# Expert mixture of an audio tower: the first matrix loaded per tile and used as the stationary operand, the hidden rows no longer transposed

## The chip, the cores and the metric

The kernel runs on one core of a Trainium2 chip. The metric is the time of one execution on the device, in microseconds (us). The engines are TensorE (PE for its matrix multiplications, PEld for its weight loads), VectorE (DVE), ScalarE (ACT), GpSimd (POOL) and SyncE (SP), which only issues DMAs here. All data are 32-bit floats. In the trace one such multiplication stands as two weight loads and two passes over the moving operand, a transposition as one of each.

## The reference, cut to what matters

An audio tower turns 32 clips into 125 tokens each (4000 tokens of width 192) and sends them through an attention layer, an attention layer with a mixture of experts, a third attention layer and a last feed-forward stage. Only the mixture is changed:

```python
def _moe(x, Wrouter, W1, W2):            # x: 4000 tokens x 192, 8 experts, 2 per token
    logits = xf @ Wrouter
    topk_w, topk_idx = jax.lax.top_k(logits, 2)
    topk_w = jax.nn.softmax(topk_w, axis=-1)
    we = zeros((N, E)).at[arange(N)[:, None], topk_idx].add(topk_w)
    for W1e, W2e, we_e in zip(W1, W2, we.T):          # W1e: 192 x 768, W2e: 768 x 192
        h = jax.nn.gelu(xf @ W1e, approximate=False)
        out += we_e[:, None] * (h @ W2e)
```

## The kernel before, in words

The kernel doesn't run every expert on every token. During the second attention layer POOL scatters each token's normalized row twice into a table in device memory, `routed`, sorted by expert; each expert's part is padded to full tiles of 128 rows. That gives 70 tiles (`TILES`), and two small integer tables, `tab`, tell of each tile where its rows start and which expert it has. After the mixture POOL gathers the results from `expert_out` for the third layer.

The mixture is a software pipeline over the 70 tiles, in a loop of two tiles (`par` 0 and 1). Every engine has its own instruction stream, and semaphores order them. For tile t, TensorE does in this order (function `tile`, lines 555 to 576):

- `hidden(1 - par, 0, e)` (547 to 553): the first half of the hidden rows of tile t+1. The stationary operand is the turned tile `xsT` (96 x 128, twice, as the 192 inputs are split 96 + 96), the moving operand is 384 columns of the expert's first matrix, which lies with all 8 experts in `region1` (`m1a`, `m1b`); the expert's number comes from a register.
- `turn_rows` (538 to 542): the rows of tile t+2, as loaded, are transposed into PSUM bank 0, 96 + 96 columns.
- six transpositions of the activated rows `act1` of tile t (566) into PSUM banks 5 and 6, after ACT's gelu (`s_gel`).
- `hidden(1 - par, 1, e)`: the second half for tile t+1.
- six multiplications with the second matrix, `m2` (574, all experts in `region2`), 192 columns each, into bank 7, once DVE has copied the transposed activated rows (`s_gtc`).

The hidden rows of two tiles have banks of their own (1 and 2, 3 and 4), so gelu has a whole tile's time. All multiplications go through the helper `mm`, line 594. ACT does one gelu of 128 x 768 per tile (1284). DVE scales and shifts the two turned halves (1698, 1700), copies the 128 x 768 transposed activated rows out of PSUM (1707), and copies the 128 x 192 result (1711). SP loads the rows of tile t+4 (`load_tile`, 485, 96 KB) after `s_mt` and stores the result of tile t (501, 96 KB) after `s_ys`. Both go to one hardware queue.

Outside the loop, SP loads `m1a` and `m1b` early (467, 468) after the set-up signal `s_set`; before the first tile it writes eight blocks of zeros (477) and waits for all scatters (481); after the mixture it loads the weights of the last stage, `a1` and `f` into `region1` and `a2` into `region2` (512 to 514).

Of the kernel before, what the change touches and what calls it, by code (L numbers as in the profile page):

```python
# [30 lines left out]
D = 192  # L31
# [6 lines left out]
FF = 768  # L38
# [82 lines left out]
def build(nc, A, out):  # L121
    cols, ncols = const_columns()
    with ExitStack() as ctx:
# [14 lines left out]
        region1 = sb("region1", [128, 2 * E * FF])  # L138
# [105 lines left out]
        act1T = region3[:, M0 + 2432:M0 + 3968].rearrange("p (b x) -> p b x", b=2)  # L244
        ys = region3[:, M0 + 3968:M0 + 4352].rearrange("p (b d) -> p b d", b=2)
        m1a = region1[0:DA, 0:E * FF]
        m1b = region1[0:DB, E * FF:2 * E * FF]
# [27 lines left out]
        BQ, BK, LN_A, LN_B, HSC, ROUT_A, ROUT_B, ANC = 0, 6, 12, 16, 20, 26, 34, 42  # L275
# [9 lines left out]
        s_m1 = sem("mixture_w1_loaded")  # L285
# [85 lines left out]
        s_mt = sem("tile_transposed_in_psum")  # L371
        s_mtc = sem("tile_transposed_in_sbuf")
        s_m1p = sem("expert_hidden_in_psum")
        s_gel = sem("expert_gelu_ready")
        s_gt = sem("expert_gelu_transposed_in_psum")
        s_gtc = sem("expert_gelu_transposed_in_sbuf")
# [73 lines left out]
        def _(sp):  # L450
# [7 lines left out]
            sp.dma_start(colsm[:, 0:42], A["cols"]).then_inc(s_cols, 16)  # L458
# [8 lines left out]
            sp.dma_start(m1a, A["m1a"]).then_inc(s_m1, 16)  # L467
            sp.dma_start(m1b, A["m1b"]).then_inc(s_m1, 16)
# [10 lines left out]
            sp.wait_ge(s_tab, 1)  # L479
            for k in range(2 * NB):  # L480
                sp.wait_ge(s_scat[k], 16 * GROUPS)
# [12 lines left out]
            sp.dma_start(w_l2, A["w2"]).then_inc(s_w2, 16)  # L494
            with sp.Fori(0, TILES // 2) as i:
                for par in range(2):

                    sp.wait_ge(s_mt, 2 * i + par + AHEAD + 1)
# [5 lines left out]
            for par in range(2):  # L504
                sp.wait_ge(s_ld[par], 16 * (TILES + LOADED) // 2)

# [5 lines left out]
            sp.dma_start(region1[:, 0:7680], A["a1"]).then_inc(s_f1, 16)  # L512
            sp.dma_start(region1[:, 7680:7680 + 2 * FF + FJ * D], A["f"]).then_inc(s_f1, 16)
# [19 lines left out]
        def mixture_tensor(pe, mm):  # L533
            pe.wait_ge(s_m1, 32)
# [1587 lines left out]
```

## Time and profile before

| | |
|---|---|
| three runs | 1833.13 us median (1832.59 to 1833.47) |
| the profiled execution, whole | 1832.43 us |
| its span, first to last instruction | 1830.5 us |
| TensorE busy / weight loads / VectorE / ScalarE / GpSimd | 95% / 74% / 48% / 36% / 21% of the span |
| the mixture's 70 tiles | about 937 to 1334 us of the span |

A row of a timeline gives the start and length of a run of like instructions on one engine, with their number. Passes of TensorE overlap at their ends, so the length of a single pass (0.27 us and more) is not what it costs. Its cost is the distance from start to start.

### The profile page before, as it was taken

The page shows a single profiled execution, that of the slowest core. Times are in us where ns is not written, and L with a number is a line of the kernel's source. Part 1 is how long each engine was busy: PE and PEld are TensorE (multiplying, and loading weights), DVE is VectorE, ACT ScalarE, POOL GpSimd, SP SyncE. Part 2 cuts the span into 40 slices and gives each one's busy share as a digit, 9 for nine tenths or more (in the row PEclk, how much of TensorE's full clock was granted, in tenths as well). Part 3 has the DMA queues.
Part 4 walks back from the last instruction along what each step waited for, and adds up shares of the span by engine and source line. Part 5 has one row for each costly group of instructions (what it writes and reads, how often), then busy time and mean ns, then how long its engine had stood idle before and what let it go on. Part 6 is the DMA issues. An engine that isn't in the chain of part 4 may idle for free.

```text
span 1830.5 us, 38688 instructions
## 1 busy us (share of the span) xinstructions
PE 1734.6 (95%) x14794; PEld 1358.7 (74%) x14795; DVE 885.9 (48%) x2252; ACT 650.5 (36%) x1860; POOL 385.6 (21%) x433
## 2 busy tenths in 40 slices
PE   3889999999999999999889999999978999989998
PEld 1478888888888788888657777777746777756776
DVE  1345555555555577777643333333314666642312
ACT  1245555555555444444212222222202333323221
POOL 0010110111011237664520000000053445202110
PEclk9999999999999999999989999999987999989997
DMA  9100000000000200010121111111152011000000
GB/s 233 26 1 1 1 1 1 1 2 1 1 1 1 105 2 19 19 32 24 31 78 34 37 34 34 34 37 34 36 194 59 19 36 26 12 9 19 16 24 4
DMA packets 41355, 58.80 MB, mean 32 GB/s; under 512 B 12627, under 2 KB 36864, under 8 KB 39968
## 3 DMA queue, kind: packets, MB, share of 16 engines
q1 hardware_dynamic: 28932, 44.43, 8.3%
q0 software_dynamic: 12288, 12.44, 2.8%
q8 instruction: 101, 1.65, 0.4%
q14 instruction: 34, 0.28, 0.0%
HBM read 39.67 MB, written 16.88 MB: 31 GB/s over the span
## 4 chain that ended last, share of the span: by engine, by line
PE 84%; POOL 5%; issue 5%; DVE 3%; DMA 2%; ACT 1%; SPq 0%; POOLq 0%; ACTq 0%; DVEq 0%
PE ps L594 75%; PE ps L693 3%; PE ps L566 3%; DMA region<-in_wo 1%; POOL routed_rows L1935 1%; POOL rstd L1889 1%; DVE region L1544 1%; PE ps L801 1%; DVE stats L1375 0%; PE ps L541 0%; POOL region L1914 0%; PE ps L848 0%; PE ps L542 0%; PE ps L930 0%; POOL xn L1904 0%
## 5 line engine op out<-in xcount | busy, mean ns | idle before, releaser
L594 PE MATMUL ps<-region 32*125 32x125 f32 (+8 forms) x7712 | 828.0, 314 | 12.6 <-ACT region L1144 3.7
L594 PEld LDWEIGHTS ps<-region 32*125 32x125 f32 (+7 forms) x7712 | 621.6, 169 | 178.9 <-issue 104.0
L594 PE MATMUL ps<-xTa,region 96*128 96x125 f32 (+2 forms) x1120 | 270.1, 324 | 3.3 <-DVE region L1807 1.7
L594 PE MATMUL ps<-xTb,region 96*128 96x125 f32 (+2 forms) x1120 | 252.9, 308 | 0.0
L594 PEld LDWEIGHTS ps<-xTa,region 96*128 96x128 f32 (+1 forms) x1120 | 171.3, 190 | 54.8 <-issue 43.0
L594 PEld LDWEIGHTS ps<-xTb,region 96*128 96x128 f32 (+1 forms) x1120 | 176.2, 192 | 23.1 <-issue 23.1
L1888 POOL TENSOR_TENSOR rstd<-mv,cst 125x4 f32<-125x4 f32 x48 | 9.5, 197 | 768.9 <-DVE mv L1379 756.9
L1284 ACT ACTIVATE region<-ps 128x768 f32<-128x768 f32 x70 | 56.7, 810 | 298.0 <-PE ps L594 298.0
L1144 ACT ACTIVATE region<-ps,mneg 125x125 f32<-125x125 f32 x384 | 135.0, 385 | 5.8 <-DVE mneg L1425 5.8
L408 POOL TENSOR_TENSOR nudge<-cst 1x1 f32<-1x1 f32 x102 | 18.6, 183 | 534.3 <-DMA expert_rows<-region 406.3
L1151 ACT COPY region<-ps 125x375 f32<-125x375 f32 x128 | 54.2, 475 | 179.9 <-PE ps L693 179.9
L1711 DVE COPY region<-ps 128x192 f32<-128x192 f32 x70 | 25.0, 358 | 170.7 <-PE ps L594 170.7
L1417 DVE TENSOR_TENSOR region<-ps,rows 125x384 f32<-125x384 f32 x64 | 35.7, 558 | 123.3 <-PE ps L594 123.3
L1144 ACT ACTIVATION_READ_ACCUMULATOR region<-ps,mneg 125x1 f32 x384 | 86.6, 226 | 0.0
L1914 POOL DMA_INDIRECT region<-expert_rows,idy x64 | 78.3, 1223 | 19.1 <-issue 19.1
L594 PE MATMUL ps<-xTa,w_l 96*128 96x125 f32 x384 | 79.8, 289 | 1.8 <-ACT xTb L1175 1.8
L1135 ACT ACTIVATE region<-ps,colsm 128x125 f32<-128x125 f32 x192 | 56.1, 364 | 61.0 <-PE ps L594 60.9
L1431 DVE TENSOR_TENSOR region<-region,rsum 125x375 f32<-125x375 f32 x128 | 73.4, 574 | 4.4
L1698 DVE TENSOR_SCALAR region<-ps,colsm 96x128 f32<-96x128 f32 x72 | 29.2, 406 | 94.7 <-PE ps L542 94.7
L594 PE MATMUL ps<-xTb,w_l 96*128 96x125 f32 x384 | 74.2, 275 | 0.0
L1302 ACT ACTIVATE region<-ps,region 128x500 f32<-128x500 f32 x48 | 32.5, 677 | 113.6 <-PE ps L594 113.6
L594 PE MATMUL ps<-region,cst 125*32 125x125 f32 (+1 forms) x1664 | 72.8, 274 | 0.0
(226 smaller groups left out, 2490.3 us busy)
## 6 DMA issues: line engine op xcount, KB each, us to landing
region<-routed_rows SPq DMA_DIRECT2D x74, 96.0 KB, 1.9
expert_rows<-region SPq DMA_DIRECT2D x70, 96.0 KB, 1.7
region<-in_m SPq DMA_DIRECT2D x1, 4608.0 KB, 13.6
region<-in_a SPq DMA_DIRECT2D x1, 3840.0 KB
region<-in_a SPq DMA_DIRECT2D x1, 2880.0 KB, 23.9
out<-region SPq DMA_DIRECT2D x8, 357.0 KB
region<-in_m1a SPq DMA_DIRECT2D x1, 2304.0 KB, 22.8
region<-in_m1b SPq DMA_DIRECT2D x1, 2304.0 KB, 32.8
```

Of the source, the lines that this page charges most:

```text
L566: last = nc.tensor.transpose(ps[:, 5 + j // 3, (j % 3) * 128:(j % 3 + 1) * 128], act1[:, par, j * 128:(j + 1) * 128], ident)
L594: return nc.tensor.matmul(o, lhsT, rhs, start=first, stop=last)
L693: last = nc.tensor.transpose(ps[0:T, 4 + k, m * T:(m + 1) * T], P0[0:T, s % 2, k, m, :], ident[0:T, 0:T])
L1135: last = nc.scalar.activation(QT0[:, s % 2, m, :], ps[:, fill_bank("q", s), m * T:(m + 1) * T], ACT.Identity, bias=column(BQ + 3 * (s % 2) ...
L1144: last = nc.scalar.activation(P0[0:T, s % 2, k, m, :], ps[0:T, k, m * T:(m + 1) * T], ACT.Exp, bias=mneg[0:T, s % 2, h:h + 1], scale=0.125 ...
L1151: nc.scalar.copy(PT0[0:T, k, :, :].rearrange("p m t -> p (m t)"), ps[0:T, 4 + k, 0:3 * T]).then_inc(c_tc, 1)
L1284: nc.scalar.activation(act1[:, par, :].rearrange("p (k x) -> p k x", k=2), ps[:, 1 + 2 * par:3 + 2 * par, 0:384], ACT.Gelu).then_inc(s_gel, 1)
L1302: nc.scalar.activation(actF[:, j, :], ps[:, j % 2, 0:GT], ACT.Gelu, bias=b1c[:, j:j + 1]).then_inc(s_fg, 1)
L1417: V.tensor_tensor(V0[0:T, s % 2, :], ps[0:T, fill_bank("v", s), 0:384], rows[0:T, c:c + 384], ALU.add).then_inc(c_ve, 1)
L1431: V.tensor_tensor(P0[0:T, s % 2, k, :, :], P0[0:T, s % 2, k, :, :], r.unsqueeze(2).to_broadcast([T, 3, T]), ALU.mult).then_inc(c_n, 1)
L1698: V.tensor_scalar(xsT[0:DA, par, 0:128], ps[0:DA, 0, 0:128], column(LN_A + 2, 1, DA), column(LN_A + 3, 1, DA), ALU.mult, ALU.add)
L1914: G.indirect_dma_start(out=got[0:T, k, b, :], out_offset=None, in_=expert_out, in_offset=bass.IndirectOffsetOnAxis(ap=idy[0:T, k, b:b + 1] ...
```

## The change

The first matrix of a tile's expert is loaded per tile from device memory (576 KB) into one of two buffers, two tiles ahead. It becomes the stationary operand, in six column blocks of 128. The 192 inputs are split into 128 + 64; the 64-row parts of two column blocks lie one above the other (partitions 0 to 63 and 64 to 127), and the turned rows' last 64 are copied to the upper partitions too. The hidden rows come out already turned, 128 columns in each of PSUM banks 0 to 5, so the six transpositions and DVE's copy of them are gone. There is one set of hidden banks instead of two. The last stage's `a1` and `f` take the place of `m1a` and `m1b` in the early loads.

```diff
-        m1a = region1[0:DA, 0:E * FF]
-        m1b = region1[0:DB, E * FF:2 * E * FF]
+        m1 = region1[:, 10368:10368 + 2 * 1152].rearrange("p (b x) -> p b x", b=2)
...
             sp.wait_ge(s_set, 1)
-            sp.dma_start(m1a, A["m1a"]).then_inc(s_m1, 16)
-            sp.dma_start(m1b, A["m1b"]).then_inc(s_m1, 16)
+            sp.dma_start(region1[:, 0:7680], A["a1"]).then_inc(s_f1, 16)
+            sp.dma_start(region1[:, 7680:7680 + 2 * FF + FJ * D], A["f"]).then_inc(s_f1, 16)
...
             sp.wait_ge(s_pad, 16 * E)
             sp.wait_ge(s_tab, 1)
+            def load_w1(t, par):
+                e = sp.value_load(tab[0:1, 1, bass.ds(t, 1)], min_val=0, max_val=E - 1)
+                sp.dma_start(m1[:, par, :], A["m1"][bass.ds(e * 128, 128), :]).then_inc(s_m1[par], 16)
+            load_w1(0, 0)
+            load_w1(1, 1)
             for k in range(2 * NB):
                 sp.wait_ge(s_scat[k], 16 * GROUPS)
...
             sp.dma_start(w_l2, A["w2"]).then_inc(s_w2, 16)
+            sp.wait_ge(s_m1p, 1)
+            load_w1(2, 0)
             with sp.Fori(0, TILES // 2) as i:
                 for par in range(2):
+                    sp.wait_ge(s_m1p, 2 * i + par + 2)
+                    load_w1(2 * i + par + 3, 1 - par)
                     sp.wait_ge(s_mt, 2 * i + par + AHEAD + 1)
...
-            sp.dma_start(region1[:, 0:7680], A["a1"]).then_inc(s_f1, 16)
-            sp.dma_start(region1[:, 7680:7680 + 2 * FF + FJ * D], A["f"]).then_inc(s_f1, 16)
             sp.dma_start(a2, A["a2"]).then_inc(s_f2, 16)
...
             def turn_rows(par, i):
                 pe.wait_ge(s_ld[par], 16 * (i + 1))
-                nc.tensor.transpose(ps[0:DA, 0, 0:128], xs[:, par, 0:DA], ident)
-                nc.tensor.transpose(ps[0:DB, 0, 128:256], xs[:, par, DA:D], ident).then_inc(s_mt, 1)
+                nc.tensor.transpose(ps[:, 6, 0:128], xs[:, par, 0:128], ident)
+                nc.tensor.transpose(ps[0:64, 6, 128:256], xs[:, par, 128:D], ident).then_inc(s_mt, 1)
...
-            def hidden(par, half, e):
-                o = ps[:, 1 + 2 * par + half, 0:384]
-                mm(o, xsT[0:DA, par, 0:128], m1a[:, bass.ds(e * FF + half * 384, 384)], True, False)
-                last = mm(o, xsT[0:DB, par, 128:256], m1b[:, bass.ds(e * FF + half * 384, 384)], False, True)
-                if half:
-                    last.then_inc(s_m1p, 1)
+            def hidden(par, i):
+                pe.wait_ge(s_m1[par], 16 * (i + 1))
+                for j in range(FJ):
+                    mm(ps[:, j, 0:128], m1[:, par, j * 128:(j + 1) * 128], xsT[:, par, 0:128], True, False)
+                for j in range(FJ):
+                    p, c = 64 * (j % 2), FF + 128 * (j // 2)
+                    last = mm(ps[:, j, 0:128], m1[p:p + 64, par, c:c + 128], xsT[p:p + 64, par, 128:256], False, True)
+                last.then_inc(s_m1p, 1)
 
             def tile(i, par):
                 t = 2 * i + par
-                e = expert_of(t + 1)
                 pe.wait_ge(s_mtc, t + 2)
-                wait(pe, s_gel, t)
-                hidden(1 - par, 0, e)
+                pe.wait_ge(s_gel, t + 1)
+                hidden(1 - par, i + par)
                 turn_rows(par, i + 1)
-                pe.wait_ge(s_gel, t + 1)
-                wait(pe, s_gtc, t)
-                for j in range(FJ):
-                    last = nc.tensor.transpose(ps[:, 5 + j // 3, (j % 3) * 128:(j % 3 + 1) * 128],
-                                               act1[:, par, j * 128:(j + 1) * 128], ident)
-                last.then_inc(s_gt, 1)
-                hidden(1 - par, 1, e)
                 e = expert_of(t)
-                pe.wait_ge(s_gtc, t + 1)
                 wait(pe, s_ys, t)
                 for j in range(FJ):
-                    last = mm(ps[:, 7, 0:D], act1T[:, par, j * 128:(j + 1) * 128],
+                    last = mm(ps[:, 7, 0:D], act1[:, par, j * 128:(j + 1) * 128],
                               m2[:, bass.ds(e * (FJ * D) + j * D, D)], j == 0, j == FJ - 1)
                 last.then_inc(s_m2p, 1)
...
-                nc.scalar.activation(act1[:, par, :].rearrange("p (k x) -> p k x", k=2),
-                                     ps[:, 1 + 2 * par:3 + 2 * par, 0:384], ACT.Gelu).then_inc(s_gel, 1)
+                nc.scalar.activation(act1[:, par, :].rearrange("p (j x) -> p j x", j=FJ),
+                                     ps[:, 0:FJ, 0:128], ACT.Gelu).then_inc(s_gel, 1)
...
                 def turned(t, par):
                     dve.wait_ge(s_mt, t + 1)
-                    V.tensor_scalar(xsT[0:DA, par, 0:128], ps[0:DA, 0, 0:128], column(LN_A + 2, 1, DA),
-                                    column(LN_A + 3, 1, DA), ALU.mult, ALU.add)
-                    V.tensor_scalar(xsT[0:DB, par, 128:256], ps[0:DB, 0, 128:256], column(LN_B + 2, 1, DB),
-                                    column(LN_B + 3, 1, DB), ALU.mult, ALU.add).then_inc(s_mtc, 1)
+                    V.tensor_scalar(xsT[0:64, par, 128:256], ps[0:64, 6, 128:256], column(LN_T + 2, 1, 64),
+                                    column(LN_T + 3, 1, 64), ALU.mult, ALU.add).then_inc(s_mlo, 1)
+                    V.tensor_scalar(xsT[:, par, 0:128], ps[:, 6, 0:128], column(LN_T), column(LN_T + 1),
+                                    ALU.mult, ALU.add)
+                    dve.wait_ge(s_mlo, t + 1)
+                    V.tensor_copy(xsT[64:128, par, 128:256], xsT[0:64, par, 128:256]).then_inc(s_mtc, 1)
                 def tile(i, par):
                     t = 2 * i + par
                     turned(t + AHEAD, par)
-                    dve.wait_ge(s_gt, t + 1)
-                    V.tensor_copy(act1T[:, par, :].rearrange("p (k x) -> p k x", k=2),
-                                  ps[:, 5:7, 0:384]).then_inc(s_gtc, 1)
                     dve.wait_ge(s_m2p, t + 1)
```

## Rows read from the trace of the kernel before

**Rows 1.** The page: busy time by engine, and the last chain by line.

```profile
PE 1734.6 (95%) x14794; PEld 1358.7 (74%) x14795; DVE 885.9 (48%) x2252; ACT 650.5 (36%) x1860; POOL 385.6 (21%) x433
...
PE ps L594 75%; PE ps L693 3%; PE ps L566 3%; DMA region<-in_wo 1%; POOL routed_rows L1935 1%; POOL rstd L1889 1%; DVE region L1544 1%; PE ps L801 1%; DVE stats L1375 0%; PE ps L541 0%; POOL region L1914 0%; PE ps L848 0%; PE ps L542 0%; PE ps L930 0%; POOL xn L1904 0%
```

**Rows 2.** Windows: length, busy time by engine, granted clock, DMA share, GB/s.

```profile
931.40:941.60 10.20, 6.09 (x12) 3.15 (x13) 4.16 (x13) 0.00 (x0) 0.00 (x0) 0.50 0.40 116
943.16:1329.93 386.77, 386.77 (x1933) 288.70 (x1932) 135.77 (x276) 99.52 (x103) 0.00 (x0) 1.00 0.12 35
```

**Rows 3.** Timeline of TensorE, one tile: start, length, line, tiles, form, number.

```profile
1004.69 0.27 PE L541 MATMUL ps<-cst,region 128*96 128x128 f32 x1
...
1004.91 0.82 PE L566 MATMUL ps<-cst,region 128*128 128x128 f32 x6
...
1010.41 0.27 PE L541 MATMUL ps<-cst,region 128*96 128x128 f32 x1
```

**Rows 4.** Timeline of the other engines in the same tile.

```profile
1005.11 0.41 DVE L1698 TENSOR_SCALAR region<-ps,colsm 96x128 f32<-96x128 f32 x1 [1.06 <-PE ps L542]
...
1005.76 0.96 DVE L1707 COPY region<-ps 128x768 f32<-128x768 f32 x1
1005.91 0.34 SPq L485 DMA_DIRECT2D region<-routed_rows  x1
...
1007.06 0.81 ACT L1284 ACTIVATE region<-ps 128x768 f32<-128x768 f32 x1 [3.41 <-PE ps L594]
...
1009.11 0.36 DVE L1711 COPY region<-ps 128x192 f32<-128x192 f32 x1 [2.39 <-PE ps L594]
```

**Rows 5.** TensorE timeline: mixture passes of 192 and 384 columns, first-layer passes of 125.

```profile
1007.12 1.79 PE L594 MATMUL ps<-region 128*128 x10
...
1009.45 1.13 PE L594 MATMUL ps<-region 96*128 x3
...
300.80 0.39 PE L594 MATMUL ps<-xTb,region 96*128 96x125 f32 x2
...
301.69 0.39 PE L594 MATMUL ps<-xTb,region 96*128 96x125 f32 x2
301.92 0.33 PE L594 MATMUL ps<-region 128*125 128x192 f32 x1
```

**Rows 6.** TensorE timeline, first layer: 64-row pairs between full-height passes.

```profile
304.52 0.81 PE L594 MATMUL ps<-region,xTb 96*125 96x384 f32 x2
305.25 0.92 PE L594 MATMUL ps<-region 64*125 64x125 f32 x12
306.10 0.37 PE L693 MATMUL ps<-cst,region 125*125 125x125 f32 x1
```

**Rows 7.** TensorE timeline, third layer: 64-column passes behind 128-column ones.

```profile
1444.12 0.38 PE L972 MATMUL ps<-cst,region 125*128 125x125 f32 x2
1444.43 0.43 PE L594 MATMUL ps<-xTa,region 96*64 96x125 f32 x2
1444.69 0.38 PE L594 MATMUL ps<-xTb,region 96*64 96x125 f32 x2
1445.01 0.50 PE L594 MATMUL ps<-region 32*125 32x125 f32 x8
```

**Rows 8.** Waits, 960 to 1300 us: sum, times, longest.

```profile
PEld ps L594 <- issue: 34.1, 91, 0.5
```

**Rows 9.** Timelines of the mixture's first hidden rows and of its last result.

```profile
936.80 6.52 PE L594 MATMUL ps<-region 96*128 x12 [0.38 <-issue]
...
1334.36 0.36 DVE L1711 COPY region<-ps 128x192 f32<-128x192 f32 x1 [2.39 <-PE ps L594]
```

**Rows 10.** DMA issues: KB each, us from issue to landing.

```profile
region<-routed_rows SPq DMA_DIRECT2D x74, 96.0 KB, 1.9
...
region<-in_wo SPq DMA_DIRECT2D x1, 576.0 KB, 24.6
...
region<-in_w SPq DMA_DIRECT2D x1, 768.0 KB, 4.4
```

More of the change, by code:

```diff
@@ L137, in build @@
         rows = sb("rows", [128, 2 * D + 768])
-        region1 = sb("region1", [128, 2 * E * FF])
+        region1 = sb("region1", [128, 7680 + 2 * FF + FJ * D + 2 * 1152])
         region2 = sb("region2", [128, E * FJ * D])
@@ L243, in build @@
         act1 = region3[:, M0 + 896:M0 + 2432].rearrange("p (b x) -> p b x", b=2)
-        act1T = region3[:, M0 + 2432:M0 + 3968].rearrange("p (b x) -> p b x", b=2)
         ys = region3[:, M0 + 3968:M0 + 4352].rearrange("p (b d) -> p b d", b=2)
-        m1a = region1[0:DA, 0:E * FF]
-        m1b = region1[0:DB, E * FF:2 * E * FF]
+        m1 = region1[:, 10368:10368 + 2 * 1152].rearrange("p (b x) -> p b x", b=2)
         m2 = region2[:, :]
@@ L273, in column @@
             return colsm[0:p, a:a + n]
-        BQ, BK, LN_A, LN_B, HSC, ROUT_A, ROUT_B, ANC = 0, 6, 12, 16, 20, 26, 34, 42
+        BQ, BK, LN_A, LN_B, HSC, ROUT_A, ROUT_B, LN_T, ANC = 0, 6, 12, 16, 20, 26, 34, 42, 46
         s_const = sem("consts_loaded")
@@ L284, in build @@
         s_w2 = sem("layer2_weights_loaded")
-        s_m1 = sem("mixture_w1_loaded")
+        s_m1 = [sem(f"tile_w1_loaded_{k}") for k in range(2)]
         s_m2 = sem("mixture_w2_loaded")
@@ L371, in build @@
         s_mt = sem("tile_transposed_in_psum")
+        s_mlo = sem("tile_low_rows_in_sbuf")
         s_mtc = sem("tile_transposed_in_sbuf")
@@ L374, in build @@
         s_gel = sem("expert_gelu_ready")
-        s_gt = sem("expert_gelu_transposed_in_psum")
-        s_gtc = sem("expert_gelu_transposed_in_sbuf")
         s_m2p = sem("expert_out_in_psum")
@@ L457, in _ @@
             sp.dma_start(rows[:, :], A["rows"].partition_broadcast(128)).then_inc(s_cols, 16)
-            sp.dma_start(colsm[:, 0:42], A["cols"]).then_inc(s_cols, 16)
+            sp.dma_start(colsm[:, 0:46], A["cols"]).then_inc(s_cols, 16)
             sp.dma_start(region1[:, 0:384], A["reat"]).then_inc(s_reat, 16)
@@ L505, in _ @@
                 sp.wait_ge(s_ld[par], 16 * (TILES + LOADED) // 2)
+                sp.wait_ge(s_m1[par], 16 * ((TILES + 4 - par) // 2))
             sp.wait_ge(s_m2p, TILES)
@@ L533, in mixture_tensor @@
         def mixture_tensor(pe, mm):
-            pe.wait_ge(s_m1, 32)
             pe.wait_ge(s_m2, 16)
@@ L580, in mixture_tensor @@
             turn_rows(1, 0)
-            e = expert_of(0)
-            hidden(0, 0, e)
-            hidden(0, 1, e)
+            hidden(0, 0)
             tile(0, 0)
@@ L1048, in _ @@
             pe.wait_ge(s_gel, TILES)
-            pe.wait_ge(s_gtc, TILES)
             pe.wait_ge(s_ys, TILES)
@@ L2064, in lay_out @@
     d["rows"] = np.concatenate([f["L0_tok_b_proj"], f["L0_attn_b_out"], bqkv[1536:]])[None]
-    cols = np.zeros((128, 42), np.float32)
+    cols = np.zeros((128, 46), np.float32)
     for k in range(2):
@@ L2069, in lay_out @@
     cols[:DA, 12:16], cols[:DB, 16:20] = ln[:DA], ln[DA:]
+    cols[:, 42:44], cols[:64, 44:46] = ln[:128, 2:4], ln[128:, 2:4]
     cols[:DA, 26:34], cols[:DB, 34:42] = f["L0_ffn_Wrouter"][:DA], f["L0_ffn_Wrouter"][DA:]
@@ L2091, in lay_out @@
     w = f["L0_ffn_W1"].transpose(1, 0, 2).reshape(D, E * FF)
-    d["m1a"], d["m1b"] = w[:DA], w[DA:]
+    w = w.reshape(D, E, FF // 256, 2, 128)
+    d["m1"] = np.concatenate([w[:128].transpose(1, 0, 2, 3, 4).reshape(E, 128, FF),
+                              w[128:].transpose(1, 3, 0, 2, 4).reshape(E, 128, FF // 2)], 2).reshape(E * 128, 1152)
     d["m2"] = f["L0_ffn_W2"].reshape(E, FJ, 128, D).transpose(2, 0, 1, 3).reshape(128, E * FJ * D)
```

## The prediction, as put on record

> **What bounds the kernel now.** The page comes first: TensorE is busy for 95% of the span, and three quarters of the chain that ended last lie on the line of its multiplications [rows 1]. The windows put the mixture's steady part, from the transposition of tile 0's iteration to that of tile 69's, at 386.77 us without any idle time of TensorE and at the full granted clock, 1.00 (2.4 GHz), with the DMA engines 12% busy [rows 2]. The waits of that stretch show the same from the other side: TensorE's multiplications lose time only to their own issue, 34.1 us in 91 places [rows 8]. So the mixture is as long as TensorE's queue: 386.77 / 69 = 5.605 us per tile, and one tile from the middle of it took 5.72 us [rows 3].
>
> What that is made of comes from start to start distances. A pass costs, by its moving columns: 192 columns (1.79 - 0.33) / 9 = 0.162 us, 125 columns under 128 stationary ones (301.69 - 300.80) / 8 = 0.111 us [rows 5] (0.33 is the length of a single pass of 192), 384 columns 1.13 for three less 0.81 for two, 0.32 us [rows 5, 6]; a transposition (0.82 - 0.27) / 5 = 0.11 us [rows 3]. A tile now has 2 + 6 transpositions (0.88), eight passes of 384 (2.57) and twelve of 192 (1.95): 5.40 us. The other 0.20 us are waits and weight loads that weren't ahead.
>
> **The change on TensorE.** *Removed*: six transpositions, 0.66 us, and eight passes of 384, 2.57 us. *Added*: 24 passes of 128 columns, in two kinds. The twelve full-height ones cost 0.111 each, 1.33 us. The twelve of 64 rows come as pairs on the upper and lower half of the array. The first layer's scores have this form: twelve such passes, issued alternately on partitions 0 and 64 into two banks, took from 305.25 to the next block at 306.10, so 0.85 us or about six slots and not twelve [rows 6]. But they aren't free of their neighbours: the pass before them starts at 304.52 + 0.32 = 304.84 and has streamed at 305.16, so 0.09 us pass before the first pair starts, and the block behind them has a first pass of 0.37 us where 0.27 is usual. I read this as the cost of changing between a full array and half arrays, twice per tile: 306.10 - 305.16 = 0.94 us for the block with both changes, and 0.10 more on the transposition that follows. The new hidden part is then 1.33 + 0.94 = 2.27 us against 2.57.
>
> The new sum per tile: hidden 2.27, the two transpositions of `turn_rows` 0.11 + 0.10 + 0.11 = 0.32, the second matrix 1.95: 4.54 us. On top comes what isn't hidden, between 0 and the 0.20 of now. I take 0.02, near the lower end, because the two things that make it now are gone from the path: the first half's address no longer comes from a register loaded just before it, and the second matrix no longer waits for DVE's copy. That gives 4.56 us per tile and 69 x (5.605 - 4.56) = 72.1 us.
>
> **The second transposition.** `turn_rows` now turns 128 + 64 columns where it turned 96 + 96. In the third layer 64-column passes behind 128-column ones start late: two passes from 1444.12 should end at 1444.34, the next starts at 1444.43 (0.09), that pair takes 0.26 and not 0.22, and the way back costs 1445.01 - 1444.90 = 0.10, with 0.10 more on the first pass after it [rows 7, 6]. If a 64-column transposition is treated so, it costs 0.33 us per tile, else nothing; no transposition before has 64 columns. I take nothing, as transpositions are another kind of pass, and keep 0.33 as the upper end. The Trainium skill (TensorEngine Tiling (Array Packing), Tile-to-Partition Mapping, Restrictions) says that column tiling excludes transpose mode for 32-bit input; by that rule the 64-column transposition runs on the full array and the sum stays at 4.56, by the rows of the third layer's multiplications it would be 4.89. No run here shows it yet.
>
> **Waits that the change adds.** With one set of hidden banks, `hidden` of tile t+1 must wait for the gelu of tile t, and so do `turn_rows` and the second matrix behind it. Now the last of the half's four passes starts at 1004.91 + 6 x 0.11 + 3 x 0.32 = 1006.53 [rows 3] and the gelu 0.53 later [rows 4]; with a pass of 0.11 in place of 0.32 that is 0.3, and the gelu takes 0.81; meanwhile TensorE has 0.32 + 1.95 us of other work. Margin over 1 us. `hidden` also waits for DVE's three steps of `turned`: the first started 0.31 after the second transposition (1004.69 + 0.11 = 1004.80), the third will start where DVE's third operation started now, 1005.76, and takes between 0.36 (the copy of 192 columns) and 0.96 (the copy of 768) [rows 4]. So it ends 1.3 to 1.9 us after that transposition, and TensorE is busy for 0.11 + 1.95 = 2.06. Covered, barely so at the far end. DVE and ACT lose work (0.96 us a tile) or keep it.
>
> **The weights per tile.** SP now waits for hidden(t+1), then issues 576 KB for tile t+3; `load_tile` and the store of tile t are queued behind. SP needs 0.84 us from a signal to an issue (the second transposition's end, 1004.80 + 0.27, to 1005.91) and 0.34 for the issue [rows 4]: 2 x 1.18 + 0.6 for the store = 3.0 us of 4.56. The landing lies between 96 KB in 1.9 us and 768 KB in 4.4 us [rows 10]; in proportion, 3.7 us is my estimate. So the weights are there 0.2 + 0.84 + 3.7 = 4.7 us after hidden(t+1) ended. They are needed when hidden(t+3) starts, 2 x 4.56 - 2.27 = 6.9 us after it. Cost nothing, with 2.2 us of cover. The rows and the result are slowed in the queue by at most those 3.7 us and have two tiles' time.
>
> **The ends.** The first tile: hidden(0) starts at 936.80 as now, at the half clock (1.2 GHz) [rows 2, 9], so 2 x 2.27 = 4.5 us, and then the gelu of tile 0 stands in the open, 0.3 + 0.81; hidden(1) ends at 944.8, where the first row of the steady part lies at 943.16: 1.6 us lost. The last tile: 1334.36 - 1329.93 = 4.43 us from its transposition to the result's copy become 0.32 + 11 x 0.162 + 0.36 = 2.46: 2.0 us gained. SP's two first weight loads stand ahead of its wait for the scatters, which it has to sit out anyway; at worst they delay the first rows by one landing, 3.7 us. The early loads grow from 4608 to 5184 KB, hidden under the whole first layer; the two loads that go from the mixture's end were not waited for there. The third layer starts as before, save that its half-clock stretches can move.
>
> **Sum.** 72.1 - 1.6 + 2.0 = 72.5 us from the profiled execution's 1832.43 us: 1759.9; the median lies 0.7 above that execution: **1760.6 us**.
>
> **The rivals.**
>
> *The 64-column transposition changes the array's mode.* For it: every 64-column multiplication of the third layer pays. Against it: it is a transposition. 0.33 x 69 = 23 us back: 1783.
>
> *The pairs don't overlap here.* Twelve slots of 0.111 and the changes instead of 0.94: 1.33 + 0.19 - 0.94 = 0.58 us, 40 us back: 1800. Against it: rows 6 have the same form, and each pair writes two banks here too.
>
> *A wait in the open.* DVE's three steps, or the register for the second matrix, late by 0.2 to 0.4 us a tile: 14 to 28 us, so 1774 to 1788. For it: the margin is thin if the copy is slow.
>
> *The changes of mode are hidden.* 0.38 us a tile less: 1734. Against it: rows 6.
>
> *Slower: the weights come late.* Place: the wait for `s_m1` in `hidden`. A buffer is filled from the end of one hidden to the start of the next but one, so two tiles can't be shorter than 0.2 + 0.84 + landing + 2.27 us. It becomes a wait from a landing of 5.8 us on, and the change loses from 7.9 us on, where a tile takes 5.6 again. For it: the 576 KB of `in_wo` took 24.6 us, queued behind other loads [rows 10]; that would give 14 us a tile and some 2400 us. Against it: only 192 KB per tile share the queue, and the engines are 12% busy [rows 2].
>
> **How the numbers follow.** Forecast 55%, with its own range 1750 to 1775 (uncovered rest 0 to 0.20 us a tile, the first rows, the clock of the third layer); 64-column mode 24%; a wait in the open 8%; weights late 5%; no overlap 5%; hidden changes 3%. From 1750 to 1788 lie the first three, over 80%. Faster than before by over 0.2% (3.7 us, about what a measurement can tell from no change) is all but the late weights: 95%; same 1%; slower 4%.
>
> **What would show it.** Right: a tile of about 4.56 us, twelve passes at 0.111 and twelve in 0.94 us, no wait of TensorE on DMA, clock 1.00. The second transposition's start and the first pass behind it tell the first rival; passes of 64 rows 0.11 apart the second; a gap ahead of the first hidden pass, and its releaser, the third and the last. The forecast is wrong if that gap exists, or if the half arrays behave otherwise under accumulation than in the scores.

## The result and the profile after

The kernel takes 1752.41 us (1751.14 to 1755.04, four runs) where the one before takes 1832.86 us (1831.77 to 1833.47): a ratio of 0.956, with a 95% interval of 0.955 to 0.958. The forecast was 1760.6 us in a range of 1750 to 1788. The direction, the mechanism and the size per tile came as forecast; 8 us more were gained.

The profiled execution has a span of 1751.2 us (1830.5 before). The page again, busy time by engine and the last chain by engine:

```profile
PE 1653.5 (94%) x15510; PEld 1363.5 (78%) x15511; DVE 839.3 (48%) x2254; ACT 650.5 (37%) x1860; POOL 385.5 (22%) x433
...
PE 84%; issue 5%; POOL 4%; DVE 3%; DMA 2%; SPq 1%; ACT 1%; POOLq 0%; ACTq 0%; DVEq 0%
```

TensorE's busy time fell by 81 us while its instructions rose by 716 [rows 1]: more passes, but short ones. DVE's fell by 47 us, which is worth nothing by itself. The mixture's steady part, and the start ahead of it, in windows (length, busy time by engine, granted clock, DMA share, GB/s), beside [rows 2]:

```profile
935.34:944.66 9.32, 7.31 (x52) 6.19 (x53) 4.68 (x15) 0.81 (x1) 0.00 (x0) 0.72 0.46 158
944.66:1257.00 312.34, 312.34 (x2625) 295.68 (x2623) 89.62 (x276) 99.51 (x103) 0.00 (x0) 1.00 0.50 174
```

From the transposition of tile 0's iteration to that of tile 69's it is 312.34 us, 4.527 us per tile for 5.605. TensorE is never idle in it, as before; the DMA engines went from 12% to 50% busy. One tile's timeline of TensorE, beside [rows 3]:

```profile
1003.51 0.33 PE L547 MATMUL ps<-cst,region 128*128 128x128 f32 x1
1003.67 0.27 PE L548 MATMUL ps<-cst,region 128*64 128x128 f32 x1
1003.78 4.32 PE L591 MATMUL ps<-region 128*128 x36
1008.03 0.33 PE L547 MATMUL ps<-cst,region 128*128 128x128 f32 x1
```

And the tile around it cut into windows at the starts of passes: twelve full-height passes, twelve of 64 rows, the two transpositions, the second matrix:

```profile
1001.20:1002.63 1.43, 1.43 (x14) 1.32 (x12) 0.36 (x1) 0.01 (x1) 0.00 (x0) 1.00 0.92 335
1002.63:1003.50 0.87, 0.87 (x13) 0.75 (x12) 0.00 (x0) 0.00 (x0) 0.00 (x0) 1.00 0.74 238
1003.50:1003.78 0.28, 0.28 (x4) 0.28 (x3) 0.00 (x0) 0.16 (x1) 0.00 (x0) 1.00 0.29 93
1003.78:1005.73 1.95, 1.95 (x14) 1.95 (x13) 0.94 (x3) 0.65 (x1) 0.00 (x0) 1.00 0.17 61
```

The reader is to see four blocks that touch: 1.43 + 0.87 + 0.28 + 1.95 = 4.53 us. In the first, the last full pass starts at 1002.433 and the first 64-row pass at 1002.638, 0.205 us later where 0.111 is a slot: 0.09 us is the change to half arrays. In the second the passes start two by two, 0.007 us apart; the first pair is followed after 0.213 us (at 1002.851), the others after 0.11, so the first costs 0.10 more. The last pair starts at 1003.298 and the transposition behind it at 1003.506, 0.09 over a slot.

What the other engines do in the same tile, beside [rows 4]:

```profile
1003.98 0.40 DVE L1694 TENSOR_SCALAR region<-ps,colsm 64x128 f32<-64x128 f32 x1 [2.12 <-PE ps L548]
...
1004.72 0.22 DVE L1699 COPY region<-region 64x128 f32<-64x128 f32 x1
...
1004.41 0.34 SPq L480 DMA_DIRECT2D region<-in_m  x1
...
1003.62 0.81 ACT L1280 ACTIVATE region<-ps 128x768 f32<-128x768 f32 x1 [2.42 <-PE ps L591]
```

The waits from 960 to 1230 us (sum, times, longest) show who waits for whom. No row has TensorE on the left, where [rows 8] had its issue:

```profile
ACT region L1280 <- PE ps L591: 184.0, 60, 3.7
DVE region L1694 <- PE ps L548: 128.2, 59, 2.2
DVE region L1706 <- PE ps L591: 62.5, 60, 1.1
```

The DMA issues of that stretch (KB each, median us from issue to landing), beside [rows 10]:

```profile
region<-in_m SPq DMA_DIRECT2D x59, 576.0 KB, 3.7
region<-routed_rows SPq DMA_DIRECT2D x60, 96.0 KB, 2.8
expert_rows<-region SPq DMA_DIRECT2D x60, 96.0 KB, 2.2
```

Where the 79.3 us of the span went, stage by stage: tile 0's iteration begins at 944.66 instead of 943.16, 1.5 us lost; the 69 tiles give 386.77 - 312.34 = 74.4; the last tile, from its transposition to its result's copy, took 4.43 us [rows 2, 9] and takes 2.43 (the copy stands in the chain at 1259.43), 2.0; and what lies behind that copy took 1830.5 - 1334.36 = 496.1 us and takes 491.8, 4.4. The last of these is no work of the mixture at all.

### The profile page after: what moved, and what is told of

It is laid out like the page before. It is cut to its first block, busy times and chain, and to the rows that moved or that the text cites. A ratio compares the mean times of both kernels' runs of the same rounds, so it can differ in the third digit from the quotient of the medians.

```text
span 1751.2 us, 39959 instructions
## 1 busy us (share of the span) xinstructions
PE 1653.5 (94%) x15510; PEld 1363.5 (78%) x15511; DVE 839.3 (48%) x2254; ACT 650.5 (37%) x1860; POOL 385.5 (22%) x433
## 4 chain that ended last, share of the span: by engine, by line
PE 84%; issue 5%; POOL 4%; DVE 3%; DMA 2%; SPq 1%; ACT 1%; POOLq 0%; ACTq 0%; DVEq 0%
PE ps L591 76%; PE ps L690 3%; DMA region<-in_wo 1%; PE ps L547 1%; POOL rstd L1884 1%; DVE region L1540 1%; PE ps L798 1%; DVE stats L1371 1%; PE ps L845 1%; POOL region L1909 0%; PE ps L548 0%; PE ps L927 0%; POOL xn L1899 0%; PE ps L969 0%; PE ps L753 0%
## 5 line engine op out<-in xcount | busy, mean ns | idle before, releaser
L591 PE MATMUL ps<-region 32*125 32x125 f32 (+9 forms) x8848 | 785.9, 295 | 13.2 <-ACT region L1140 3.7
L591 PEld LDWEIGHTS ps<-region 32*125 32x125 f32 (+8 forms) x8848 | 679.3, 172 | 108.9 <-issue 63.0
L1694 DVE TENSOR_SCALAR region<-ps,colsm 64x128 f32<-64x128 f32 x72 | 28.9, 402 | 164.2 <-PE ps L548 164.2
L591 PE MATMUL ps<-region,xTa 96*125 96x384 f32 (+1 forms) x192 | 72.3, 458 | 0.0
```

What stands on the lines that cost most here:

```text
L591: return nc.tensor.matmul(o, lhsT, rhs, start=first, stop=last)
L1694: V.tensor_scalar(xsT[0:64, par, 128:256], ps[0:64, 6, 128:256], column(LN_T + 2, 1, 64), column(LN_T + 3, 1, 64), ALU.mult, ALU.add).then ...
```

## The experiments

Ten further kernels ran; `after_again` and `late_loads_timed` are the changed kernel and `late_loads` once more. The table gives each one's time (median, range, runs), its mean time per tile between the first transpositions of successive tiles in the steady part (without its first tile, of 5.25 us, for `full_height`; the usual time of two tiles, halved, for the last three), the mixture from the first rows' transposition to the end of the last result's copy, what lies behind that in the span, and how long the granted clock was at half in the second stretch at half clock there. All columns but the first are of the one profiled execution. Four kernels have a single run; what they show is read from their tiles.

| kernel | us | tile | mixture | behind | half clock |
|---|---|---|---|---|---|
| before | 1832.86 (1831.77 to 1833.47, 4) | 5.605 | 400.4 | 495.8 | 14 |
| after | 1752.41 (1751.14 to 1755.04, 4) | 4.527 | 324.4 | 491.4 | 7 |
| after_again | 1754.01 (1750.83 to 1756.81, 5) | 4.527 | 326.7 | 491.7 | 7 |
| pairs_apart | 1778.49 (1776.24 to 1780.75, 2) | 4.853 | 347.7 | 492.1 | 7 |
| full_height | 1781.61 (1779.17 to 1788.16, 4) | 4.853 | 351.4 | 500.2 | 17 |
| weights_once | 1755.50 (1755.12 to 1756.07, 4) | 4.527 | 326.7 | 491.6 | 7 |
| weights_twice | 1790.52 (1) | 4.854 | 346.9 | 503.0 | 20 |
| weights_thrice | 1857.98 (1) | 5.850 | 417.9 | 496.2 | 7 |
| copy_late | 1785.57 (1) | 4.913 | 352.6 | 496.3 | 14 |
| late_loads | 1761.17 (1) | 4.527 | 324.3 | 501.8 | 20 |
| late_loads_timed | 1754.55 (1753.71 to 1756.92, 5) | 4.527 | 326.6 | 491.6 | 7 |
| two_tiles | 1747.97 (1742.09 to 1751.87, 5) | 4.35 | 313.9 | 498.4 | 17 |
| two_tiles_fed | 1746.74 (1743.15 to 1747.65, 5) | 4.35 | 312.0 | 495.6 | 14 |
| two_tiles_rows_first | 1745.47 (1743.60 to 1751.04, 6) | 4.35 | 310.0 | 495.7 | 17 |

Beside these runs the kernel before had single times from 1827.2 to 1840.7 us.

**Do the 64-row passes share a slot because they lie on different halves?**

```diff
-                for j in range(FJ):
+                for j in (0, 2, 4, 1, 3, 5):
                     p, c = 64 * (j % 2), FF + 128 * (j // 2)
```

> The 64-row passes of a tile go in the order 0, 2, 4, 1, 3, 5 instead of 0 to 5, so that neighbours use the same half of the array; operands and results are the same. Theory: a pair shares a slot only because its parts lie on different halves. Then twelve passes take eleven or twelve slots of 0.111 us instead of six, 0.56 to 0.67 us more per tile, 69 times: 39 to 46 us, so 1791 to 1798 us. Rival: a 64-row pass is cheaper for another reason than its neighbour on the other half; then the time stays at 1752 us, and the starts in the trace stay in pairs.

1778.5 us, 24 to 26 more. Neither theory had the size. The tile takes 4.853 us, and all that it grew lies in the window of the twelve 64-row passes, where 0.87 was:

```profile
1001.20:1002.40 1.20, 1.20 (x13) 1.07 (x12) 0.00 (x0) 0.00 (x0) 0.00 (x0) 1.00 0.62 192
```

So neighbours on one half do cost slots of their own: a series of six passes starts at 1001.209, 1001.422, 1001.533, 1001.645 and on, 0.11 apart after the first, and no longer two by two. But the growth is 0.33 us and not 0.56 to 0.67. A second series, told by its first pass of 0.37 us like that of the first, starts at 1001.540, beside the third pass of the first series. By the kernel's order it comes behind all six of them. I read that as passes of the other half starting three passes ahead of their turn; the records don't name the half, so this is a reading of the two series and of a block that is three slots shorter than twelve passes in a row. Without alternation the tile is as long as it is with full-height passes alone (the next experiment), so the pairs then gain nothing.

**What do the pairs and the change to half arrays cost against full-height passes?**

```diff
-        m1 = region1[:, 10368:10368 + 2 * 1152].rearrange("p (b x) -> p b x", b=2)
+        m1 = [region1[0:DA, 10368:10368 + 2 * FF], w_l1[0:DA, 0:2 * FF]]
...
+                for k in range(2):
+                    for j in range(FJ):
+                        c = FF * k + 128 * j
+                        last = mm(ps[:, j, 0:128], m1[par][:, c:c + 128], xsT[0:DA, par, 128 * k:128 * (k + 1)],
+                                  k == 0, k == 1)
```

> The changed kernel with the old split 96 + 96: 24 full passes per tile, no pairs, no copy to the upper partitions, the same 576 KB per tile. Theory: six pair slots and the two changes of the array's mode cost 2.30 us with the full passes, 24 passes alone cost 24 x 0.1115 = 2.68, and the 0.055 us that the second transposition starts late goes: 4.527 + 0.38 - 0.055 = 4.85 us per tile, 69 x 0.32 = 22 us more than the changed kernel, 1774 us. All passes and transpositions should then be 0.111 us apart without a gap. Rival: the gaps round the pairs belong to the change of operand or of the accumulation and not of the array's mode; then they stay, 0.29 us more per tile, and the time is 1795 us.

The tile takes 4.853 us, where 4.85 was expected. Its timeline of TensorE has the transpositions and the first pass of the second matrix 0.11 us apart:

```profile
1001.75 0.28 PE L547 MATMUL ps<-cst,region 128*96 128x128 f32 x1
1001.86 0.27 PE L548 MATMUL ps<-cst,region 128*96 128x128 f32 x1
1001.97 2.12 PE L591 MATMUL ps<-region 128*128 x12
```

So the gaps round the pairs in the changed kernel (0.09 ahead, 0.10 on the first pair, 0.09 behind, 0.055 on the next transposition, 0.34 in all) belong to the change of the array's mode: with only full-height passes they are gone. The Trainium skill says so without a price (TensorEngine Tiling (Array Packing), Tiling Modes, Key Properties: a change of mode drains TensorE); the trace agrees. The pairs are worth 0.326 us per tile, 22.5 us in all. The time is 1781.6 us and not 1774. The profiled execution, the longest of the four with 1788.2 us, shows where such time goes: tile 0's iteration began 4 us later after the first rows (947.97 - 934.54 = 13.4 us, 9.3 in the changed kernel), and behind the mixture the half clock lasted 17 us instead of 7 and in a later stretch 17 instead of 10.

**Is the weight stream hidden, and when does it come late?** In `weights_once` the loads of the loop are left out; in the other two each load is followed by one or two more, into memory that nobody reads, and TensorE waits for all of them. The heart of `weights_twice`:

```diff
                 sp.dma_start(m1[:, par, :], A["m1"][bass.ds(e * 128, 128), :]).then_inc(s_m1[par], 16)
+                sp.dma_start(w_l1[:, 1152 * par:1152 * (par + 1)],
+                             A["m1"][bass.ds(e * 128, 128), :]).then_inc(s_m1[par], 16)
...
-                pe.wait_ge(s_m1[par], 16 * (i + 1))
+                pe.wait_ge(s_m1[par], 32 * (i + 1))
```

Of `weights_once`:

```diff
-            sp.wait_ge(s_m1p, 1)
-            load_w1(2, 0)
...
-                    sp.wait_ge(s_m1p, 2 * i + par + 2)
-                    load_w1(2 * i + par + 3, 1 - par)
```

> The first matrix is loaded for tiles 0 and 1 only, and every later tile uses one of these two; the loads in the loop are left out, so that the rows get the wrong expert. Theory: the weight stream is hidden altogether, so its absence changes nothing: 1752 us within 3 us, a tile 4.53 us. The routed rows should land in 1.9 us again instead of 2.8. Rival: the stream costs something on its way (the SBUF reads of the engines, the queue's stores): the kernel becomes faster by more than 4 us.

> Each tile's 576 KB are loaded twice, the second time into memory that nobody reads, and TensorE waits for both. In the changed kernel the load lands 0.8 + 3.7 = 4.5 us after the hidden passes that freed its buffer and is needed 2 x 4.527 - 2.30 = 6.75 us after them. Theory: a second load is there 1.7 us later if the engines work at the full rate that their share of 0.50 at 173 GB/s stands for (346 GB/s), so at 6.2 to 6.5 us, just inside the cover, and the tile stays at 4.53 to 4.6 us; if the landing grows in proportion (7.4 us) two tiles take 0.8 + 0.3 + 7.4 + 2.3 us and one 5.4, which is 60 us more. Expected 1752 to 1812 us, nearer the lower end. Rival: the stream already sets the pace with its 3.7 us; then a doubled stream gives 2 x 4.53 us per tile and over 2000 us.

> As with two loads, but two further loads of 576 and 536 KB per tile, and the first tiles' loads stand behind the wait for the scatters. Theory: now the weights must come late. By the full rate of 346 GB/s the 1.93 MB of a tile take 5.6 us; by the round of one buffer, two tiles take 0.8 + 0.7 + 3.7 + 3.3 + 2.3 = 10.8 us, 5.4 each. So 5.4 to 5.6 us per tile, 60 to 75 us more and a few at the start: 1815 to 1835 us, with a wait ahead of every hidden block that a load ends. Rival: landings grow in proportion to the bytes (10.7 us): 14.5 us for two tiles, 1940 us. Rival on the other side: no wait, the time of the changed kernel.

Windows from 970 to 1230 us of none, one (the changed kernel), two and three loads (the granted clock, the DMA share and GB/s are the last three columns); for two the main wait, for three the main wait and the loads in the same stretch:

```profile
970.00:1230.00 260.00, 260.00 (x2181) 246.28 (x2180) 74.92 (x232) 83.67 (x87) 0.00 (x0) 1.00 0.15 43
```

```profile
970.00:1230.00 260.00, 260.00 (x2189) 246.00 (x2188) 74.12 (x229) 83.42 (x87) 0.00 (x0) 1.00 0.50 175
```

```profile
970.00:1230.00 260.00, 249.37 (x2047) 229.46 (x2047) 69.24 (x214) 77.34 (x81) 0.00 (x0) 1.00 0.85 285
...
PEld ps L593 <- DMA w_l<-in_m: 16.8, 22, 2.0
```

```profile
970.00:1230.00 260.00, 217.70 (x1705) 193.68 (x1703) 58.48 (x180) 64.74 (x67) 0.00 (x0) 0.99 0.94 333
...
PEld ps L595 <- DMA region<-in_m: 55.0, 43, 2.6
...
region<-in_m SPq DMA_DIRECT2D x45, 576.0 KB, 4.5
w_l<-in_m SPq DMA_DIRECT2D x45, 576.0 KB, 5.6
region<-in_m SPq DMA_DIRECT2D x45, 536.0 KB, 7.2
```

Without the stream the tile takes the same 4.527 us: it is wholly hidden. Only the other landings change, the rows' 1.9 us for 2.8 and the results' 1.6 for 2.2. With two loads the second lands after 5.6 us and is late for some tiles (22 waits of TensorE's weight loads in 54 tiles; the median tile 4.58, the mean 4.85): the end of the cover. The time, 1790.5 us, lies inside the range, but not near its lower end. With three the DMA engines are 94% busy at 333 GB/s, nearly every tile waits (43 of 45), and 1.93 MB at 333 GB/s make 5.8 us of the 5.85, more than the 5.4 to 5.6 expected. That kernel is slower than before, 1858 us against 1827 beside it, one run each. So the prediction's rival on the slower side is real, and lies at about three times the bytes.

**How much later may DVE's third step be?**

```diff
                     dve.wait_ge(s_mlo, t + 1)
+                    for k in range(2):
+                        V.tensor_copy(w_l1[:, FF * k:FF * (k + 1)], w_l1[:, 2 * FF:3 * FF])
```

> DVE makes two copies of 128 x 768 between buffers that nobody else uses ahead of the third step of each turned tile. Theory: the third step ends 0.79 us before the next hidden pass starts, so DVE's added time d shows as d - 0.79 us of waiting per tile and not at all below that. A copy takes between 0.22 us (64 x 128 in the changed kernel) and 0.96 us (128 x 768 out of PSUM before); at 0.96 the tile takes 1.13 us more and the kernel 78 us, 1830 us; at 0.5 each 0.21 us and 1767 us. The wait must be that of the first hidden pass on DVE. Rival: the hidden passes are held back by something else as well (the gelu, the queue), and the added time shows in full or not at all.

Timelines of DVE and TensorE in one tile:

```profile
1000.74 1.01 DVE L1700 COPY w_l<-w_l 128x768 f32<-128x768 f32 x2
1001.76 0.22 DVE L1701 COPY region<-region 64x128 f32<-64x128 f32 x1
...
1002.22 2.47 PE L591 MATMUL ps<-region 128*128 128x128 f32 x24 [0.21 <-DVE region L1701]
```

The two copies add 1.01 us, 0.5 each, and the wait is that on DVE. The tile grew by 0.30 and 0.47 us by turns, 0.39 in the mean, and not by 1.01 - 0.79 = 0.22: from DVE's end at 1001.98 to the pass 0.24 us go by, with the signal and the weight load in them. So the real cover is nearer to 0.6 us than to the 0.79 that the two rows' distance shows, and the one run took 1785.6 us where 1767 was forecast. Why the tiles grow by two amounts in turn stays open.

**Do the moved loads matter?** `a1` and `f` go back behind the mixture.

```diff
-            sp.dma_start(region1[:, 0:7680], A["a1"]).then_inc(s_f1, 16)
-            sp.dma_start(region1[:, 7680:7680 + 2 * FF + FJ * D], A["f"]).then_inc(s_f1, 16)
...
+            sp.dma_start(region1[:, 0:7680], A["a1"]).then_inc(s_f1, 16)
+            sp.dma_start(region1[:, 7680:7680 + 2 * FF + FJ * D], A["f"]).then_inc(s_f1, 16)
             sp.dma_start(a2, A["a2"]).then_inc(s_f2, 16)
```

> The loads of the last stage's weights go back to the end of the mixture, as before the change; all else is as in the changed kernel. Theory: nobody waits for them at either place: 1752 us, with up to 5 us either way from the stretches of half clock behind the mixture, the tile at 4.527 us and 24.5 us from the last result's copy to the third layer's first transposition as now. Rival: 5184 KB in the queue delay the gathered rows, and the third layer starts up to 15 us later, by their time at 346 GB/s.

> The changed kernel once more, beside the next two on one chip. Theory: the mixture, from the first transposition of rows to the last result's copy, takes 324 us again, a tile 4.527 us; what follows it takes 464 to 474 us, by how long the half clock lasts in the third layer, so that single times differ by some 5 us: 1751 to 1761 us. Rival: the 464 us behind the mixture belong to the change (its shorter stream of the last tile); then they come again, and before stays at 469.

> The loads of the last stage's weights at the end of the mixture, timed. Theory: the single look was long behind the mixture by chance; the median is that of the changed kernel within 4 us. Rival: loads beside the start of the third layer keep its clock low or delay it, and the median is 6 to 10 us above that of the changed kernel.

The first, single run gave 1761 us, nine above the changed kernel, with the mixture unchanged and the excess behind it; timed on one chip, the two are 1754.0 and 1754.6 us. The place of the loads is worth nothing that can be measured. What was long in the single run is the half clock, 38 and 20 us in its two stretches behind the mixture; late_loads_timed, with the loads in the same place, has 27 and 7. The stretch behind the mixture of the changed kernel came again as 491.7 us, which is what the rival in after_again foretold. late_loads_timed, weights_once and pairs_apart have it too, but all three hold the changed mixture, so they don't refute that rival; that it isn't always so in kernels with the change is shown by late_loads with 501.8.

**Can the price of the mode be paid every second tile?** All three forms take the full passes of two tiles, then their pairs, the four transpositions, and the second matrix of both. Cut to the hidden passes:

```diff
+                for a in range(2):
+                    k = 2 * q + a
+                    pe.wait_ge(s_m1[k], 16 * (n + 1))
+                    for j in range(FJ):
+                        mm(block(a, j), m1[k][:, j * 128:(j + 1) * 128], xsT[:, a, 0:128], j < 2, False)
+                for a in range(2):
+                    k = 2 * q + a
+                    for j in range(FJ):
+                        p, c = 64 * (j % 2), FF + 128 * (j // 2)
+                        last = mm(block(a, j), m1[k][p:p + 64, c:c + 128],
+                                  xsT[p:p + 64, a, 128:256], False, j >= FJ - 2)
+                    last.then_inc(s_m1p, 1)
```

> Two tiles are taken together: full passes of both, then the 64-row pairs of both, then the four transpositions, then the second matrix of both; four weight buffers and four of activated rows, hidden rows of one tile in two banks. Hidden and transpositions that no tile needs at the end are dropped. Theory: the price of going to half arrays and back is 0.29 + 0.055 us and is paid per change, not per pass; paid every second tile, two tiles take 2 x 4.527 - 0.35 = 8.70 us, 35 times 0.35 = 12 us saved, and 2.6 us for what is dropped; the gelu of the first two tiles stands in the open as now. 1736 to 1741 us. Rival: the price is paid per pair or per accumulation; then only the 2.6 us come, 1749 to 1751 us. Second rival: a wait (the gelu of the second tile, DVE's six steps) comes into the open and eats the gain.

The fed form:

```diff
-                        sp.wait_ge(s_m1p, 2 * p + a + 1)
-                        load_w1(2 * p + 4 + a, 2 * q + a)
+                        sp.wait_ge(s_m1p, 2 * p + a + 3)
+                        load_w1(2 * p + 6 + a, 2 - 2 * q + a)
...
-            pair(0, 0, 0)
+            rows_out(0, 0, 0)
+            pe.wait_ge(s_mtc, 4)
+            pe.wait_ge(s_gel, 2)
+            hidden(1, 0)
+            for a in range(2):
+                turn_rows(2, a)
+            rows_out(0, 1, 1)
             pair(1, 1, 1)
```

> Two tiles together as before, with two waits taken away: the second matrix of tile 0 goes ahead of the hidden passes of tiles 2 and 3, and the next weights are asked for as soon as their buffers are free and not behind the results of the tiles before. Theory: 8.70 us for two tiles as measured, and the mixture falls from 313.9 us to 310.5 to 312 us (1.8 and 1.0 us of waits); 12 to 14 us below the changed kernel, 1738 to 1743 us beside 1752. Rival: the waits only move, and the time is that of the first form.

And the last one, against the fed form:

```diff
-            for k in range(4):
+            for k in range(2):
                 load_w1(k, k)
...
                 load_tile(AHEAD + par, par)
+            for k in range(2, 4):
+                load_w1(k, k)
```

> As the fed form, but only the first two tiles' weights are asked for ahead of the scatters; those of tiles 2 and 3 come after the rows of tiles 0 to 3. Theory: with four loads ahead of them the first rows were turned 10.5 us after the stage before had left TensorE, with two loads 5.8 to 7.6 us; so the mixture starts some 3 us sooner, and the time falls from 1746.7 to some 1743 to 1744 us, 8 to 12 us below the changed kernel. Rival: the first rows wait for the scatters and not for the queue; then the gap stays at 10.5 us or was chance, and the time stays at 1746 to 1748 us.

Timeline of TensorE, two_tiles_fed:

```profile
1015.04 0.33 PE L559 MATMUL ps<-cst,region 128*128 128x128 f32 x1
1015.21 0.27 PE L560 MATMUL ps<-cst,region 128*64 128x128 f32 x1
1015.32 0.27 PE L559 MATMUL ps<-cst,region 128*128 128x128 f32 x1
1015.43 0.27 PE L560 MATMUL ps<-cst,region 128*64 128x128 f32 x1
...
1023.75 0.33 PE L559 MATMUL ps<-cst,region 128*128 128x128 f32 x1
```

Two tiles take 1023.75 - 1015.04 = 8.71 us, as expected (8.70): the price is paid per change and not per pass. These rows also show whose the 0.055 us are: only the first transposition behind the pairs has them (0.17), while the 64-column ones start and are followed at 0.11.

The mixture is 314, 312 and 310 us where the changed kernel has 324 to 327. Of the fed form's waits, those of 1.8 and 1.0 us went as meant, but 0.7 and 0.4 us came in their place at 961 to 963 us. All three kernels missed their forecasts (1736 to 1741, 1738 to 1743 and 1743 to 1744 us), and their times (1748.0, 1746.7 and 1745.5, on three chips) can't be told apart. Against the changed kernel the time fell less than the mixture: 1746.7 us (1743.15 to 1747.65) beside 1754.0 (1750.83 to 1756.81) on the same chip, 7 us; as ratios to the kernel before 0.952 (0.949 to 0.955) and 0.957 (0.954 to 0.960), whose intervals overlap, though each of the five runs of the fed form is shorter than each of the five of the changed kernel. In the profiles the rest is given back behind the mixture, 496 to 498 us where the changed kernel has 491.5.

The last form's question was whether the first rows wait for the weights in the queue. Their first transposition, with TensorE's idle time ahead of it, in the kernel before, the changed one, the fed form and the last one (no, two, four and two weight loads ahead of the rows):

```profile
934.31 0.42 PE L541 MATMUL ps<-cst,region 128*96 128x128 f32 x1 [5.39 <-DMA region<-routed_rows]
```

```profile
935.34 0.45 PE L547 MATMUL ps<-cst,region 128*128 128x128 f32 x1 [7.59 <-DMA region<-routed_rows]
```

```profile
937.97 0.44 PE L559 MATMUL ps<-cst,region 128*128 128x128 f32 x1 [10.50 <-DMA region<-routed_rows]
```

```profile
938.88 0.45 PE L561 MATMUL ps<-cst,region 128*128 128x128 f32 x1 [6.86 <-DMA region<-routed_rows]
```

The gap of the last form is 6.9 us, inside the 5.8 to 7.6 of two loads, and not the fed form's 10.5. So its theory held for the gap, and its rival fell: the first rows do wait behind the weights. In the profiles of the changed, the fed and the last form, they landed 0.3 us after the last weights asked for ahead of them. The rows came no sooner in the span (938.9 us against 938.0) only because in this execution the stage before left TensorE 4.5 us later (932.0 against 927.5), for a reason that isn't shown; and the gain of 3 us isn't shown in the time.

The two-tile forms are the fastest that I ran, about 0.4% better than the changed kernel.

## Why the prediction came out, point by point

| step | forecast, us | profile, us |
|---|---|---|
| twelve full passes and the change to half arrays | 1.33 + 0.09 | 1.43 |
| the pairs, up to the transposition | 0.85 | 0.87 |
| `turn_rows` | 0.32 | 0.28 |
| second matrix | 1.95 | 1.95 |
| not hidden | 0.02 | 0 |
| 69 tiles | -72.1 | -74.4 |
| the first tile | +1.6 | +1.5 |
| the last tile | -2.0 | -2.0 |
| behind the mixture | 0 | -4.4 |
| sum | -72.5 | -79.3 |

**The tile.** The terms came from rows of other layers, and each is within 0.04 us. `turn_rows` was sized too large: the first transposition costs 0.166 and not 0.21. The rest that isn't hidden is 0: both reasons named for it are gone, as argued, and no wait came instead. (The 34.1 us of [rows 8] are idle time of the weight loads, not of the passes, which had none [rows 2].) Together 2.3 us of the 6.8 that the sum missed.

**The first tile** came out at 1.5 us for 1.6 partly by luck, as two errors cancel. The first hidden passes began at 937.54 us and not at 936.80 [rows 9], since the first rows waited behind the weights in the queue; and they took 3.8 us and not 4.5, since they didn't run at half clock to their end (0.72 granted in the window from 935.34 to 944.66). In after_again tile 0's iteration began 2.2 us later after the first rows than here (11.5 us for 9.3).

**The 64-column transposition** costs nothing of its own: from it to the next pass 0.109 us go by. Nothing was the right choice, and the rule quoted from the Trainium skill (TensorEngine Tiling (Array Packing), Tile-to-Partition Mapping, Restrictions), that column tiling and a 32-bit transposition exclude each other, agrees. That rival (24%) fell, as did the one without overlap; pairs_apart shows that without alternation the loss would have been 0.33 us per tile.

**The covers.** The gelu starts 0.31 us after the last pass, as forecast. DVE's third step takes 0.22 us, below both bounds given (0.36 and 0.96), so it ends 1.27 us after the second transposition's start (1003.67) instead of 1.3 to 1.9. SP's issue comes 0.8 us after the hidden passes end, and the landing is 3.7 us, equal to the estimate in proportion to the bytes; in the loop no single one took more than 3.9. The forecast's marks for late weights (a wait from a landing of 5.8 us on, a loss from 7.9) were of the right size: two loads with 5.6 us for the second made some tiles wait, but three with 7.2 for the third already lost.

**Behind the mixture** lies the term that was mis-sized: "The third layer starts as before, save that its half-clock stretches can move". It does the same work, but was 4.4 us shorter, more than half of what the forecast missed. Its second stretch at half clock lasted 7 us where it lasted 14 before; half the difference, 3.4 us, is my estimate of what that is worth. Whether this is chance or the change's doing isn't shown. Such lengths differ between two executions of one kernel (late_loads). But the kernel before was profiled only once, and on the chip of after_again the medians lie 77.6 us apart (1831.58 before) where the mixtures differ by 73.7, so some 4 us are left there too.

## What to carry to other kernels

Where one engine's queue is the time, a change can be sized to a per cent by adding slots, each read from start to start in a row of the same form, even from another layer. Half-height passes pay when neighbours alternate halves and the blocks are gathered, since going to half arrays and back costs about as much as three passes of 128 columns (0.35 us). A stream of weights is free up to the landing that its buffers leave room for; doubling its bytes shows the distance to that point better than its median landing does. But weights asked for ahead of a stage's first rows in the same queue hold these rows up: two loads came with 5.6 to 8.5 us of idle TensorE ahead of the first rows, four with 8.8 (weights_twice) to 10.5.

## What the runs showed of the hardware beyond what I expected

TensorE has no work for some 9 us and later for 6.8 us behind the mixture, and each time its granted clock falls to half, 1.2 GHz. The second stretch at half clock is not of one length. Windows of the kernels before, after, full_height and late_loads, on it or nearly so (length, busy time by engine, granted clock, DMA share, GB/s):

```profile
1398.70:1412.70 14.00, 11.73 (x84) 9.36 (x84) 2.46 (x3) 2.63 (x9) 11.59 (x12) 0.51 0.21 45
```

```profile
1322.90:1329.70 6.80, 4.11 (x41) 2.98 (x42) 0.03 (x1) 0.42 (x2) 5.91 (x7) 0.50 0.07 20
```

```profile
1350.00:1367.00 17.00, 13.35 (x97) 10.51 (x98) 2.92 (x5) 2.63 (x9) 13.38 (x14) 0.55 0.19 44
```

```profile
1323.50:1344.50 21.00, 16.22 (x134) 12.60 (x135) 4.92 (x9) 3.05 (x11) 14.41 (x15) 0.51 0.15 38
```

The same stage of the same code stayed at half clock for 7, 14, 17 or 20 us, the stretch ahead of it for 27 us and in three kernels (two and three loads, late_loads) for 31 to 38, and with that the part behind the mixture took 491 to 503 us. One kernel, late_loads, had 20 us in one profile and 7 in another. This spread of about 0.7% stands over every comparison of this kernel, which is why the tile and the mixture are compared by their own rows here. What decides the length stays open: the two-tile forms had 14 or 17 us in three profiles of three, the changed kernel 7 in two of two, which is too few to lay it to the two-tile order.
